# Four-layer graph network on one Trainium2 core: in the third layer, DMA transposes in place of TensorE's, tiles shared out anew between ScalarE and VectorE, and the projection on the edge direction on GpSimd

## The chip, the cores and the metric

One Trainium2 chip, one of its cores. The metric is the device time of one execution in microseconds, median of three runs.

## The reference

12,500 nodes with 32 features, 200,000 edges sorted by destination, four layers one after another: an edge perceptron with a maximum over the edges of a node, an attention layer, a tensor-product layer, and two graph convolutions. The change is in the third (the tensor product). Per edge it computes, with `W1` 10 x 16 and `W2` 16 x 896:

```python
xs = concat(x[src, :8], x[dst, :8])                       # 16 scalars
xv = concat(x[src, 8:].reshape(8, 3), x[dst, 8:].reshape(8, 3))   # 16 vectors
n  = edge_vec / norm(edge_vec);  y1, y2 = harmonics of n
h  = sqrt(2) * relu(emb @ W1 / sqrt(10))                  # 16 hidden
w  = (h @ W2 / 4).reshape(7, 16, 8)
s, g = sums over u of xs[u] * w[..] and (xv[u] . y1) * w[..]
v  = sums over u of xs[u] * y1 * w, xv[u] * w, and xv[u] * y2 * w
out = segment_sum([tanh(s), tanh(g) * v] * gain * edge_weight, dst)
```

`xv . n`, one number for each of the 16 vectors, is the projection on the edge direction.

## The kernel before

Edges lie on 128 partitions, 1568 on each (`J`), in 28 chunks of 56 columns (`NCH`, `JC`). Chunks alternate between two halves of the buffers (`b`). In the third layer a chunk has 14 steps (`NG`) of four columns (`G`), so the layer has 392 steps; eight columns (`V`, two steps) are one unit of the split, seven units a chunk. Every engine has its own function `step2(i, b, c, s)` (step `s` of chunk `c`), which `steps` calls in order: the order of the work is written out by hand in these functions, and engines meet through semaphores only.

What happens to a chunk:

- SyncE (`body2`, before L450) loads the destination rows (`dst_rows`, 896 KB) and the ten edge features (280 KB in rows of 40 bytes), the source indices, and stores the scanned rows of an earlier chunk. It waits for `spread_done2` and `split2`.
- GpSimd gathers 56 times 128 source rows by index (`take_rows`; L482 is the line of the gather), five in each of the first twelve steps, for the chunk after the running one.
- VectorE spreads the destination rows over the edges by 32 scans (`spread_part`, L1183, in steps 0 to 3), and in step 11 projects the next chunk's vectors on the edge direction (`project`: three products L1472, two sums L1477 and L1480, each on 896 elements).
- The 96 features of an edge are split into high, middle and low bf16 parts: ScalarE copies the high part (`split_high`), GpSimd subtracts (`split_rest`, L577), ScalarE copies the middle part (`split_mid`), GpSimd subtracts again (`split_low`, L584), which lets semaphore `split2` rise. The copies of ScalarE all have line L605.
- TensorE transposes the parts, twelve 128 x 128 blocks a step, into PSUM banks 0 and 1 (L923); ScalarE copies them to `tz` in SBUF in two copies (L605).
- TensorE multiplies each of the four columns of a step with the weights: four matmuls for vectors and hidden values (L944), two for scalars (L949). The 768 + 16 results of a column are a tile of two banks of `y`. There are three such places in PSUM; columns 0 and 2 share one: `place = (0, 1, 0, 2)`.
- ScalarE applies relu to the 16 hidden values of each column (`relu2`, L754). VectorE multiplies columns 0 to 2 with them (`product`, L1486); ScalarE multiplies column 3 in 16 instructions (L744). VectorE sums over the 16 hidden values, two columns in one reduce (`sum_pair`, L1496).
- A chunk later ScalarE takes tanh (`tanh2`, L760) and VectorE combines (`combine2`, steps 4 to 6, L1447 to L1458) and scans over edges (`segment_part`, steps 7 and 8, L1158).

Matmuls, relus, products and sums of a step run one step behind its transposes (`behind`, lag 1). ScalarE's order in a step is: relu 0 and 1, the two copies of the turned blocks, relu 2, one half of a split (high in even, middle in odd steps), relu 3, the 16 products of column 3. TensorE's is: columns 0 and 1, twelve transposes of the next step, columns 2 and 3. VectorE's is: product 0, sum of the last pair of the step before, products 1 and 2, sum of the first pair, then what is due by step number. GpSimd's is: five gathers, one half of a split.

## Time and profile before

| | us |
|---|---|
| median of 3 runs | 11578.35 |
| lowest, highest | 11568.02, 11596.62 |
| the profiled execution | 11589.63 |
| its span | 11587.8 |
| busy in the span: TensorE, VectorE | 7813.8, 7190.8 |
| busy in the span: ScalarE, GpSimd | 3470.4, 8259.0 |
| mean granted TensorE clock, of full | 0.829 |

PE is TensorE (PEld its weight loads), DVE VectorE, ACT ScalarE, POOL GpSimd, SP SyncE; a q behind a name means the engine's queue. A group of instructions reads: line, engine, operation, output <- input, shapes, count | busy us, mean ns of one | idle us before them and what ended it. Busy times are of the instructions' own spans, which can overlap by a tenth or two of a microsecond on one engine. Times of the timeline are from the start of the span.

### The profile page before, as it was taken

Reading aid. Unit: us, or ns where it says so; the run is one execution under the profiler, and the core shown is the slowest. Engines: PE = TensorE matmul, PEld = TensorE weight load, DVE = VectorE, ACT = ScalarE, POOL = GpSimd, SP = SyncE. Lnnn points to the kernel's source line nnn. Section 1 sums busy time; section 2 is a strip of 40 time slices with the busy share of each in tenths; the row PEclk is TensorE's granted clock in tenths of the full one; section 3 lists DMA queues with packets and bytes.
Section 4 is the critical chain, followed back from the end, with each engine's and each line's share of the span. In section 5 each row is a group of like instructions: output and inputs, shape, how many; then the busy total and the mean of one; then the engine's idle time right before and its main releaser. Section 6 shows DMA issues by size and latency. Waiting matters only on the chain.

```text
span 11587.8 us, 134976 instructions
## 1 busy us (share of the span) xinstructions
PE 7813.8 (67%) x40912; PEld 4336.1 (37%) x40912; DVE 7190.8 (62%) x12427; ACT 3470.4 (30%) x11176; POOL 8259.0 (71%) x8210
## 2 busy tenths in 40 slices
PE   2289999528888812666666666663877775877772
PEld 2245555314444401333333333331444442444441
DVE  9622332236666643999999999994555552655553
ACT  0034433200000003777777777770000001000000
POOL 6777777577777767767767676746777775777776
PEclk9966666569999956999999999996988885988886
DMA  3135444211111111111111111101111111111111
GB/s 126 16 51 69 62 61 61 36 21 32 31 31 32 34 36 23 24 31 24 30 25 29 26 24 31 24 19 29 30 30 30 30 30 27 30 30 30 30 30 27
DMA packets 909217, 402.55 MB, mean 35 GB/s; under 512 B 752361, under 2 KB 879606, under 8 KB 908525
## 3 DMA queue, kind: packets, MB, share of 16 engines
q1 hardware_dynamic: 658730, 269.24, 10.7%
q0 software_dynamic: 250048, 128.35, 7.8%
q8 instruction: 168, 2.75, 0.1%
q14 instruction: 271, 2.22, 0.1%
HBM read 227.06 MB, written 169.99 MB: 34 GB/s over the span
## 4 chain that ended last, share of the span: by engine, by line
POOL 51%; issue 22%; DVE 15%; PE 5%; ACT 5%; DMA 1%; DVEq 1%; ACTq 0%; POOLq 0%; SPq 0%
POOL zin L482 32%; POOL ea L482 6%; ACT prod L744 4%; POOL fetched L482 4%; DVE prod L1486 3%; DVE att L1496 3%; DVE fetched L1496 3%; PE psum L944 3%; POOL spread L487 3%; POOL dst_rows L482 2%; POOL att L482 2%; POOL qtemp L482 2%; DVE zout L1158 2%; DVE zin L1183 1%; PE psum L949 1%
## 5 line engine op out<-in xcount | busy, mean ns | idle before, releaser
L482 POOL DMA_INDIRECT zin<-table,idx x5432 | 5311.0, 978 | 1695.8 <-issue 1580.6
L887 PE MATMUL psum<-zin,dst_rows 128*128 128x448 bf16 (+1 forms) x17640 | 3715.2, 368 | 1016.9 <-DVE dst_rows L1278 1013.7
L887 PEld LDWEIGHTS psum<-zin,dst_rows 128*128 128x128 bf16 x17640 | 1743.4, 100 | 2728.1 <-DVE dst_rows L1278 1073.1
L944 PE MATMUL psum<-wz,tz 128*128 128x400 bf16 x6272 | 1484.1, 364 | 1131.6 <-DVE prod L1486 1126.9
L638 ACT ACTIVATE dst_rows<-ident,rest 128x128 f32<-128x128 f32 x843 | 337.9, 401 | 4179.4 <-PE psum L878 4179.4
L744 ACT ACTIVATE prod<-psum,hid 128x48 f32<-128x48 f32 x6272 | 1262.2, 391 | 100.8 <-PE psum L949 81.2
L944 PEld LDWEIGHTS psum<-wz,tz 128*128 128x128 bf16 x6272 | 597.6, 104 | 1750.0 <-DVE prod L1486 1262.6
L1486 DVE TENSOR_TENSOR prod<-psum,hid 128x768 f32<-128x768 f32 x1176 | 1082.5, 948 | 224.1 <-ACT hid L754 188.5
L1289 DVE TENSOR_TENSOR hid<-psum,dst_rows 128x448 f32<-128x448 f32 (+1 forms) x840 | 526.3, 627 | 982.7 <-PE psum L887 982.7
L605 ACT ACTIVATE tz<-psum 128x512 bf16<-128x512 bf16 (+4 forms) x1205 | 857.3, 759 | 755.7 <-PE psum L853 411.8
L1278 DVE TENSOR_TENSOR dst_rows<-psum,part_row 128x896 bf16<-128x896 f32 x843 | 909.2, 1078 | 16.7 <-DVE carry L1324 10.0
L482 POOL DMA_INDIRECT ea<-table,src_idx x728 | 688.9, 946 | 221.9 <-issue 221.9
L1317 DVE TENSOR_TENSOR_SCAN zout<-psum,carry,zin 128x56 f32<-128x56 f32 (+1 forms) x1792 | 425.4, 312 | 659.4 <-DMA zin<-table,idx 659.4
L949 PE MATMUL psum<-wz,tz 128*128 128x384 bf16 x3136 | 833.6, 350 | 0.0
L1293 DVE TENSOR_REDUCE zin<-hid 128x32 f32<-128x448 f32 (+1 forms) x840 | 792.9, 944 | 28.8
L867 PEld LDWEIGHTS psum<-w,hid 64*128 64x128 f32 x3136 | 577.1, 274 | 474.2 <-issue 463.7
L1496 DVE TENSOR_REDUCE fetched<-prod 128x96 f32<-128x1536 f32 x392 | 683.0, 1742 | 0.6 <-ACT prod L744 0.6
L1496 DVE TENSOR_REDUCE att<-prod 128x96 f32<-128x1536 f32 x392 | 683.0, 1742 | 0.0
L860 PE MATMUL psum<-tz,w 96*64 96x512 f32 x784 | 644.5, 918 | 0.3 <-ACT tz L605 0.3
L867 PE MATMUL psum<-w,hid 64*128 64x32 f32 x3136 | 622.8, 354 | 0.0
L482 POOL DMA_INDIRECT fetched<-rows,end_idx x500 | 502.2, 1004 | 157.8 <-issue 150.8
L577 POOL TENSOR_TENSOR rest<-zin,ea 128x768 f32<-128x768 f32 x196 | 323.9, 1652 | 368.0 <-ACT ea L605 365.7
(268 smaller groups left out, 7762.3 us busy)
## 6 DMA issues: line engine op xcount, KB each, us to landing
rows<-zout SPq DMA_DIRECT2D x112, 896.0 KB, 3.9
zin<-table,idx POOLq DMA_INDIRECT x5432
rows<-zout SPq DMA_DIRECT2D x28, 952.0 KB, 3.9
spread<-ea SPq DMA_DIRECT2D x33, 784.0 KB
zin<-in_a SPq DMA_DIRECT2D x28, 896.0 KB, 10.7
zin<-spread SPq DMA_DIRECT2D x28, 896.0 KB, 16.8
dst_rows<-spread SPq DMA_DIRECT2D x28, 896.0 KB
ea<-table,src_idx POOLq DMA_INDIRECT x728
```

Source lines behind the costliest of these rows:

```text
L482: return pool.indirect_dma_start(out=dst, out_offset=None, in_=src, in_offset=bass.IndirectOffsetOnAxis(ap=index, axis=0))
L605: return act.activation(dst, src, ACT.Copy)
L744: ins = act.activation(by_hidden[0][:, :, :, k], by_hidden[1][:, :, :, k], ACT.Copy, scale=hid[:, 0, 48 + k:49 + k])
L860: pe.matmul(bank[2 + g % 2][0:64, :], w01[:, :], tz[0:ZW, g % 2, 0:512], start=True, stop=True).then_inc(sem("hidden0"), 1)
L867: ins = pe.matmul(bank[4 + g % 2][:, j * F:(j + 1) * F], hid[0:64, g % 2, j * P:(j + 1) * P], w02[:, :], start=True, stop=True)
L887: ins = pe.matmul(picked_p[odd][:, 0:n], hot_rows[odd][:, way, :], thirds(k)[third][:, way, :], start=(way == 0 and third == 0), stop=(way ...
L944: ins = pe.matmul(y[:, place[j], 1, 0:NB], rows_[1 + r], wz[q][:, NA + r * NB:NA + (r + 1) * NB], start=(r == 0 and q == 0), stop=(r == 1 ...
L949: ins = pe.matmul(y[:, place[j], 0, 0:NA], rows_[0], wz[q][:, 0:NA], start=(q == 0), stop=(q == 1))
L1278: tt(hot_rows[odd], shown_p[odd].unsqueeze(1).broadcast_to([P, WAYS, P]), part_row[:, :].unsqueeze(2).broadcast_to([P, WAYS, P]), ALU.is_equal
L1293: dve.tensor_reduce(zrow(b, table_w[k])[:, POOLED + r, 0:w], line.rearrange("p v w -> p w v"), AX.X, ALU.add).then_inc(sem(f"chosen_row{k} ...
L1486: tt(prod[:, j].rearrange("p (a o k) -> p a o k", a=2, k=16), y[:, place[j], :, 0:NA].rearrange("p a (o k) -> p a o k", k=16), hid[:, 0, 1 ...
L1496: dve.tensor_reduce(eo[b][:, G * g + 2 * q:G * g + 2 * q + 2, :].rearrange("p j w -> p (j w)"), prod[:, 2 * q:2 * q + 2].rearrange("p j (o ...
```

## The change

- **Transposes.** SyncE issues one DMA transpose a step (`turn`): twelve blocks of 128 x 128 bf16, 393 KB, from `parts` to `tz`, both in SBUF. It waits for the split of the unit (`split2`, in even steps) and for the tiles of the step two before (`column2`), which frees the buffer. TensorE's transposes and ScalarE's copies of them are gone, and TensorE waits for the DMA's semaphore. SyncE's loads and stores are put between the transposes: store of the chunk before in step 11, indices in step 2, edge features and destination rows for the chunk after the next in step 12.
- **Places.** PSUM banks 0 and 1 become a fourth place for `y`, one for each column. `prod` has six places instead of four.
- **Tiles.** Relu runs on two columns at a time, twice a step, with two buffers of `hid`. In odd steps ScalarE scales columns 2 and 3 (32 instructions), in even steps column 3 (16); VectorE multiplies two or three columns. ScalarE's order in a step is: two relus, the scaled tiles, one half of a split (now middle in even, high in odd steps, each a step earlier than before against the tiles). TensorE and ScalarE have no lag of a step any more.
- **Projection.** It goes from VectorE to GpSimd in four quarters of 14 columns, five operations of 224 elements each, in steps 5, 7, 9 and 10, each behind a wait for its quarter of the gathers and two waits for its own results.
- **Gathers.** Four in each of the fourteen steps instead of five in twelve; they run four steps further ahead, so the first sixteen of a chunk are issued in the last four steps of the chunk two before it.

The diff, cut to its core:

```diff
-TAKES = 5
+TAKES = 4
+AHEAD = 4
+QUARTER = JC // 4
...
-        prod = prod_f[:, 0:4 * 768].rearrange("p (b w) -> p b w", b=4)
+        prod = prod_f[:, 0:6 * 768].rearrange("p (b w) -> p b w", b=6)
...
-        y = psum[:, 2 * 512:8 * 512].rearrange("p (j a w) -> p j a w", j=3, a=2)
-        place = (0, 1, 0, 2)
+        y = psum[:, :].rearrange("p (j a w) -> p j a w", j=4, a=2)
...
         def next_split(b, c, s):
-            v = s // 2 + 1
-            return (b, c, v) if v < NV else (1 - b, c + 1, 0)
+            v = (s + 3) // 2
+            return (b, c, v) if v < NV else (1 - b, c + 1, v - NV)
...
+            def turn(i, b, c, s):
+                n = c * NG + s
+                if s % 2 == 0:
+                    hold(sp, sem("split2"), c * NV + s // 2 + 1)
+                if not (isinstance(n, int) and n < 2):
+                    hold(sp, sem("column2"), G * (n - 1))
+                blocks = 3 * G * (s % 2)
+                sp.dma_start_transpose(
+                    tz_b[:, s % 2].rearrange("p j s e -> p (j s) e"),
+                    parts[:, (b + s // 2) % 2, blocks:blocks + 3 * G].rearrange("p j k f -> p (j k f)")
+                    ).then_inc(sem(f"transposed2_{s % 2}"), 16)
+                if s == 11 and not (isinstance(c, int) and c == 0):
+                    store_rows(2, i if b else i - 1, 1 - b, c - 1)
...
+                if s == 2:
+                    load_idx(2, b, c + 2)
+                if s == 12:
+                    load_a10(b, c + 2)
+                    load_dst_rows(c + 2)
...
+            def project(i, b, c, quarter):
...
+                hold(pool, sem(f"gathered2_{b}_{quarter}"), 16 * QUARTER * (i + 1))
+                if quarter == 0:
+                    hold(pool, sem("spread_done2"), c + 1)
+                    hold(pool, sem(f"loaded2_{b}"), 16 * (i + 1))
+                for k in range(3):
...
+                    ins = pool.tensor_tensor((q, *temp)[k], both, along_k.unsqueeze(2).unsqueeze(3).broadcast_to(
+                        [P, QUARTER, 2, 8]), ALU.mult)
+                ins.then_inc(sem("q_steps2"), 1)
+                hold(pool, sem("q_steps2"), 2 * n + 1)
+                pool.tensor_tensor(q, q, temp[0], ALU.add).then_inc(sem("q_steps2"), 1)
+                hold(pool, sem("q_steps2"), 2 * n + 2)
+                pool.tensor_tensor(q, q, temp[1], ALU.add).then_inc(sem("ready2"), 1)
...
             def step2(i, b, c, s):
-                if s < -(-JC // TAKES) and not (isinstance(c, int) and c >= NCH - 1):
-                    take_rows(i if b == 0 else i + 1, 1 - b, c + 1, TAKES * s, TAKES * (s + 1))
+                if s < NG - AHEAD:
+                    if not (isinstance(c, int) and c >= NCH - 1):
+                        take_rows(i if b == 0 else i + 1, 1 - b, c + 1, TAKES * (s + AHEAD), TAKES * (s + AHEAD + 1))
+                elif not (isinstance(c, int) and c >= NCH - 2):
+                    if s == NG - AHEAD:
+                        hold(pool, sem("split_rest"), NV * (c + 1))
+                    take_rows(i + 1, b, c + 2, TAKES * (s + AHEAD - NG), TAKES * (s + AHEAD - NG + 1))
                 if nxt := next_split(b, c, s):
-                    (split_rest if s % 2 == 0 else split_low)(*nxt)
+                    (split_rest if s % 2 else split_low)(*nxt)
+                if s in (5, 7, 9, 10) and not (isinstance(c, int) and c >= NCH - 1):
+                    project(i if b == 0 else i + 1, 1 - b, c + 1, (5, 7, 9, 10).index(s))
...
             def step2(i, b, c, s):
...
+                n = c * NG + s
+                for pair in range(2):
+                    relu2(n, s, pair)
+                act.wait_ge(sem("relu2"), 2 * n + 2)
+                after(act, sem("summed2"), 2 * n - 2)
+                if s % 2:
+                    scale_tile(s, 2)
+                scale_tile(s, 3)
+                if nxt := next_split(b, c, s):
+                    (split_high if s % 2 else split_mid)(*nxt)
...
             def step2(i, b, c, s):
...
+                pe.wait_ge(sem(f"transposed2_{s % 2}"), 16 * (NG // 2 * c + s // 2 + 1))
+                for j in range(G):
                     if j == 3:
-                        after(pe, sem("act_product2"), m)
+                        after(pe, sem("act_product2"), n)
+                    elif j == 2 and s % 2 == 0:
+                        after(pe, sem("act_wide2"), NG // 2 * c + s // 2)
                     else:
-                        after(pe, sem("product2"), 3 * m + (0, -1, 1)[j])
+                        after(pe, sem("product2"), done - (3 if s % 2 else 2) + j + 1)
...
-                    product(n, 0)
+                    product(n, g, 0)
...
-                    product(n, 1)
-                    after(dve, sem("summed2"), 2 * n)
-                    product(n, 2)
-                    sum_pair(n, bb, g, 0)
+                    product(n, g, 1)
+                    if g % 2 == 0:
+                        product(n, g, 2)
+                    sum_pair(cc, bb, g, 0)
...
-                if s == 11 and not last:
-                    for part in range(3):
-                        project(ni, nb, c + 1, part)
```

## Rows read from the trace of the kernel before

**Rows 1.** The page's slices, 40 of 290 us each: VectorE's busy tenths.
```profile
DVE  9622332236666643999999999994555552655553
```
**Rows 2.** Timeline of SyncE's queue: start us, us; stores of scanned rows, two chunks apart.
```profile
4707.24 0.36 SPq L381 DMA_DIRECT2D rows<-zout  x1
...
4943.05 0.36 SPq L381 DMA_DIRECT2D rows<-zout  x1
```
**Rows 3.** Window: length; busy PE, PEld, DVE, ACT, POOL; clock, DMA share, GB/s.
```profile
4600.00:7600.00 3000.00, 1962.77 (x12744) 1103.67 (x12744) 2809.73 (x3801) 2220.00 (x8172) 2072.44 (x1763) 0.92 0.14 27
```
**Rows 4.** Waits of VectorE, ScalarE, GpSimd, 4600 to 7600: us, times, longest us.
```profile
DVE prod L1486 <- ACT hid L754: 170.6, 116, 2.6
...
ACT hid L754 <- PE psum L944: 562.3, 423, 4.9
...
POOL rest L577 <- ACT ea L605: 306.5, 70, 10.9
...
POOL ea L584 <- ACT ea L605: 220.6, 52, 5.6
```
**Rows 5.** Groups by line, 4300 to 8400 us, which holds the whole third layer.
```profile
L744 ACT ACTIVATE prod<-psum,hid 128x48 f32<-128x48 f32 x6272 | 1262.2, 391 | 100.8 <-PE psum L949 81.2 <-ACT hid L754 18.9
...
L605 ACT ACTIVATE tz<-psum 128x1024 bf16<-128x1024 bf16 (+1 forms) x786 | 608.7, 847 | 153.6 <-PE psum L923 133.9 <-PE psum L822 17.8
...
L577 POOL TENSOR_TENSOR rest<-zin,ea 128x768 f32<-128x768 f32 x196 | 323.9, 1652 | 368.0 <-ACT ea L605 365.7
...
L605 ACT ACTIVATE ea<-zin 128x1536 bf16<-128x1536 f32 x196 | 291.0, 1485 | 207.9 <-DVE zin L1480 207.9
L754 ACT ACTIVATE hid<-psum 128x16 f32<-128x16 f32 x1568 | 289.8, 242 | 622.7 <-PE psum L944 606.9 <-issue 4.4
...
L605 ACT ACTIVATE ea<-rest 128x768 bf16<-128x768 f32 x196 | 165.0, 842 | 1.8 <-POOL rest L577 1.8
...
L1472 DVE TENSOR_TENSOR qtemp<-zin,ea 128x896 f32<-128x896 f32 x56 | 58.5, 1087 | 0.0
...
L1477 DVE TENSOR_TENSOR zin<-zin,qtemp 128x896 f32<-128x896 f32 x28 | 30.6, 1092 | 1.0
...
L1472 DVE TENSOR_TENSOR zin<-zin,ea 128x896 f32<-128x896 f32 x28 | 30.3, 1084 | 69.4 <-issue 69.4
```
**Rows 6.** Groups by line of GpSimd, 4600 to 7600 us: the gathers.
```profile
L482 POOL DMA_INDIRECT zin<-table,idx x1409 | 1488.6, 1056 | 396.0 <-issue 353.7 <-POOL ea L584 16.4 <-ACT ea L605 16.1
```
**Rows 7.** Timeline of all engines, 5021 to 5025 us: pace of products and tiles.
```profile
5021.30 1.81 DVE L1486 TENSOR_TENSOR prod<-psum,hid 128x768 f32<-128x768 f32 x2
...
5023.03 1.74 DVE L1496 TENSOR_REDUCE att<-prod 128x96 f32<-128x1536 f32 x1
...
5023.17 0.85 PE L944 MATMUL psum<-wz,tz 128*128 128x400 bf16 x4 [1.21 <-DVE prod L1486]
...
5024.18 0.84 PE L944 MATMUL psum<-wz,tz 128*128 128x400 bf16 x4
```
**Rows 8.** DMA issues, 4600 to 7600 us: count, KB each, median us to landing.
```profile
rows<-zout SPq DMA_DIRECT2D x25, 896.0 KB, 4.2
...
zin<-in_a SPq DMA_DIRECT2D x26, 280.0 KB, 6.4
```
**Rows 9.** DMA of 4943 to 4955 us, then 4962 to 4974: packets, MB, share.
```profile
q1 hardware_dynamic: 288, 1.84, 41.4%
...
q1 hardware_dynamic: 7328, 0.32, 43.6%
```
**Rows 10.** Stretches of 4 us around an idle TensorE: busy us, then granted clock.
```profile
4967.00:4971.00 4.00, 0.41 (x2) 0.23 (x3) 3.93 (x5) 0.20 (x1) 0.00 (x0) 0.61 1.04 60
4971.00:4975.00 4.00, 4.00 (x15) 1.87 (x14) 4.00 (x4) 2.04 (x4) 1.01 (x1) 0.54 0.00 0
```
**Rows 11.** Timeline of 4429 to 4439 us: scans on VectorE, a gather beside them.
```profile
4429.88 7.33 DVE L1183 TENSOR_TENSOR_SCAN zin<-pen,carry_in,dst_rows 128x56 f32<-128x56 bf16 x32 [124.04 <-DMA dst_rows<-spread]
...
4432.47 5.54 POOL L482 DMA_INDIRECT zin<-table,idx  x1 [0.30 <-issue]
```

More of the change, by code:

```diff
@@ L448, in body2 @@
                              ).then_inc(sem(f"loaded2_{b}"), 16)
-                if not isinstance(i, int):
-                    store_rows(2, i - 1, b, c - 2)
-            chunks(sp, body2)
-            store_rows(2, HALF - 1, 0, NCH - 2)
+            for b in range(2):
+                load_idx(2, b, b)
+                load_a10(b, b)
+            sp.wait_ge(sem("spread"), 16 * NT * 3)
+            load_dst_rows(0)
+            load_dst_rows(1)
+            def turn(i, b, c, s):
[11 more added lines that the diff above has]
+                    store_rows(2, i if b else i - 1, 1 - b, c - 1)
+                if isinstance(c, int) and c >= NCH - 2:
+                    return
+                if s == 2:
[3 more added lines that the diff above has]
+                    load_dst_rows(c + 2)
+            steps(sp, turn, 0)
             store_rows(2, HALF - 1, 1, NCH - 1)
@@ L926, in step2 @@
-                if at:
-                    columns(at, 1)
-            def columns(at, half):
-                _, _, cc, g = at
-                m = cc * NG + g
-                if half == 0:
-                    pe.wait_ge(sem("transposed_copied2"), m + 1)
-                for j in range(2 * half, 2 * half + 2):
+                n, done = c * NG + s, vector_products(c, s)
+                pe.wait_ge(sem(f"transposed2_{s % 2}"), 16 * (NG // 2 * c + s // 2 + 1))
+                for j in range(G):
@@ L1527, in _ @@
                 spread_part(2, 0, 0, 0, zrow(0, ZW), pen, part)
-            for part in range(3):
-                project(0, 0, 0, part)
             steps(dve, step2, 1)
-            sum_pair(NCH * NG - 1, 1, NG - 1, 1)
+            sum_pair(NCH - 1, 1, NG - 1, 1)
             for part in range(3):
```

167 lines of the change are left out of this document (67 added, 100 removed).

## The prediction

> **What bounds the kernel now.** I read the slices first, to find the stage that the diff touches, then one window inside it, the waits there, the costliest groups and last the order of single instructions. In the slices VectorE stands at nine tenths from slice 17 to 27 [rows 1]: that is the third layer. It holds 392 steps (28 chunks of 14) and lasts 118 us a chunk: two stores of scanned rows, two chunks apart, are issued 235.8 us apart [rows 2]. In 3000 us of it VectorE is busy 2810, ScalarE 2220, GpSimd 2072, TensorE 1963 [rows 3]. So VectorE is nearest to full (94%), and what is left of its time is waiting for ScalarE's relu: 170.6 us [rows 4], 6.7 a chunk. GpSimd's 2072 deceives: it issues gathers, and 396.0 / 1409 = 0.28 us of issue lies before each [rows 6]. It truly waits only where a half of the split waits for ScalarE, 306.5 + 220.6 us [rows 4], 20.8 a chunk; the other 97.3 us it cannot give up. ScalarE's own waits are for TensorE (562.3 us), whose tiles wait for products. It is a ring of engines, each nearly full, not one bound engine.
>
> **What the change takes off.** VectorE: products fall from 3 to 2.5 a step. Two in a row take 1.81 us and the next instruction starts 1.73 after their start [rows 7], so 0.87 each: 7 x 0.87 = 6.1 us a chunk. The projection's five instructions are 58.5 + 30.6 + 30.6 + 30.3 = 150 us over 28 chunks [rows 5]: 5.4. VectorE's 110.5 us of work become 99.0. TensorE loses twelve transposes a step, which nothing now waits for long. ScalarE loses the copies of the turned tiles, 608.7 / 28 = 21.7 us, and half its relus (56 to 28, at 289.8 / 1568 = 0.19 [rows 5]: 5.3), and gets seven more scaled tiles at 3.0: +21. (1262.2 / 392 is 3.2 us for the sixteen instructions of a tile [rows 5]; the last 0.2 of it lies under the next instruction.) Its 2220 / 3000 x 118 = 87 us become about 81.
>
> **What it puts on GpSimd.** Twenty operations on 224 elements a chunk. No row shows a GpSimd operation of this shape. The nearest is the split's, 768 elements in 1.652 us [rows 5]: by size alone 0.48, and I take 0.55 with a start cost, 0.40 as the low end and 1.1 as the high one (rows of eight elements and broadcasts at twice the price per element). With two waits for its own results, 0.35 together, a quarter is 5 x 0.55 + 0.35 = 3.1 us; four are 12.4. GpSimd then has 97.3 + 12.4 = 109.7 us, more than VectorE. It also loses slack: the quarters stand in steps 5, 7, 9 and 10, and it can't work ahead there, since each half of a split waits for ScalarE, and cannot make up later what it loses there.
>
> **The new ring.** The transposes go to SyncE's DMA queue, and a new loop closes over four steps: high part (ScalarE, end of step 2v-3), rest 1.65 and low part 1.65 [rows 5] with four gathers between them at (1488.6 + 396.0) / 1409 = 1.34 [rows 6], 5.3 (GpSimd), transpose L, four tiles at 1.0, as one begins at 5023.17 and the next at 5024.18 [rows 7] (TensorE), relu 0.2, one scaled tile 3.0, mid part 0.8, two relus 0.4, two scaled tiles 6.2, high part 1.4, hand-overs 0.1 each, 0.8. The sum is 25.4 + L for four steps. The high and mid parts are 291.0 / 196 = 1.48 and 165.0 / 196 = 0.84 [rows 5].
>
> L is not in the trace: 128 x 1536 bf16, 393 KB, SBUF to SBUF. The nearest rows are a store of 896 KB, 4.2 us from issue to landing, and the 280 KB of short rows, 6.4 us [rows 8]. A row of a block here is 256 bytes, between the two, so between 2.5 (a third of the store's data, with the same fixed part) and 8 (many short pieces, in order behind others). I take 4.2. The Trainium skill's page "DMA: Bandwidth & Descriptors" (Latency and other measured facts) gives 261 GB/s for such transposes. An estimate by that page: 1.5 us of data, so L near 3.5 with a fixed part, and the sum would be 1.4 us a chunk lower.
>
> **Two costs that come with it.** First, the transposes share SyncE's queue with loads. Step 12 now puts the 280 KB of short rows and the 896 KB of destination rows ahead of the next transposes. The first kept the engines 43.6% of 12 us busy, 5.2; store and destination rows together 41.4%, 5.0 [rows 9], so some 7.5 us stand ahead of one transpose. One step's period is its cover; I count 3.3 (ends 0 and 7.5). Second, the clock. With the twelve transposes gone, TensorE is idle from its fourth tile to the arrival of the next transpose. Where it idled for 3.6 of 4 us, the granted clock was 0.61 of full, and in the next 4 us 0.54 [rows 10]: all but the lower level, 1.2 of 2.4 GHz, at which a tile takes twice as long. If the first two tiles of each even step are cold, that is 7 x 2.0 = 14 us a chunk; before, the clock was 0.92 over the stage [rows 3]. I take 5 (ends 0 and 14).
>
> **Sum.** Steps 5 to 10 go by GpSimd: six steps at 97.3 / 14 = 6.95 plus four quarters, 41.7 + 12.4 = 54.1. The other eight go by the loop: (25.4 + 4.2) / 4 = 7.4, 59.2. With 3.3 and 5.0 the chunk is 121.6 us, 3.6 over 118; 28 of them cost 101. The start costs 13 more: chunk 0's projection on GpSimd is 12.4 instead of 5.4 behind the first 56 gathers, and twenty gathers (sixteen more ahead of the steps) go before the low part that step 2 needs, some 6 of it uncovered. VectorE's relief buys nothing: its 99 us lie under this. At nothing stand the destination rows' load (two steps, 15 us, lie between its issue and the scans that need it; if they don't cover it, up to 5 us a chunk), the stores in step 11 (nobody needs them for a chunk), the index loads (a chunk ahead) and the six product buffers instead of four, which let ScalarE run a step ahead of the reduces; the ring above already lets it. SyncE's other waits queue behind a late low part: the transposes, the two loads and the store. None is nearer than the transposes, and TensorE waits for those. The profiled execution took 11589.6 us; +114 gives 11,704. It stands 11 above the median of the three runs, so the forecast is **11,690 us**. About 0.3%, 35 us, is what a measurement here can tell from no change.
>
> **Rivals.** *Faster: the transposes are short and warm.* If L is 2.5, loads hide, the clock stays and a quarter is 2.35, the ring gives 51.1 + 55.8 = 106.9, below the next floor. That floor is ScalarE and VectorE: ScalarE has 12.0 us per two steps, plus 2.3 in which its second relu of the odd step waits (the product that frees its tile ends 4.3 after the first relu, two tiles take 2.0 more, and ScalarE's even step is done after 4.0); steps 9 to 13 then take 35.8. VectorE has 2.5 products at 0.87 and two sums at 1.74 - 0.08 [rows 7], 5.5 a step, and of its 99.0 another 22 us of scans and combining in steps 0 to 8: 9 x 5.5 + 22 + 2 of waits = 73.5. The chunk is 109.3: -244 + 13, 11,350 us. For it speaks that VectorE is the fullest engine now; against it, that L must be under 2.4 if loads and clock cost what I count. Half of it would give 11,470.
>
> *Slow transposes.* L is 8: the eight steps take 66.8, the cold tiles come in every even step (14), and the chunk is 54.1 + 66.8 + 3.3 + 14 = 138: 12,150 us. For it: short pieces took 6.4 us for less data [rows 8].
>
> *GpSimd is the bound.* At 1.1 us an operation a quarter is 5.85, +11 a chunk: 12,000 us. It would also be held up by VectorE: while a burst of scans ran from 4429.88 to 4437.2, a gather issued at 4432.47 took 5.54 us [rows 11], where the mean is 1.06 [rows 6]. GpSimd's added operations fall in steps 5, 7, 9, 10, in part beside combining and scans. The Trainium skill's page "SBUF — State Buffer" says that VectorE with two SBUF inputs and GpSimd hold a shared pair of ports exclusively (section SBUF: two separate sides); by that page the added operations are blocked, and block the scans, in whole instructions. The stretched gather agrees.
>
> *Nothing moves:* gain on VectorE and the longer ring cancel, 11,543 to 11,613.
>
> **Chances.** Forecast (slower, 11,615 to 11,900) 0.38; faster 0.27; nothing moves 0.10; slow transposes 0.15; GpSimd 0.10. The range reaches from 11,430, short of the fast rival's full gain, to 12,100, most of the two slow ones. Faster 0.27, same 0.10, slower 0.63.
>
> **What would show it.** Right: a chunk near 121.6 us between stores; TensorE's waits before a step's first tile put down to a DMA into the turned rows, some 30 us a chunk; VectorE waiting for relu more than 6.7; GpSimd's wait for the high part at 10 to 18; the granted clock under 0.92. Wrong: the transposes land under 2.4 us or the new operations are near 0.4, with VectorE at 95% or more of a shorter chunk; or TensorE hardly waits for the DMA. L, the price of a GpSimd operation and the clock are each read from one row.

## The result, and the profile after

The changed kernel takes 11,846.65 us (median of 4 runs, 11,833.67 to 11,863.51) against 11,587.49 of the kernel before (4 runs, 11,568.02 to 11,608.02): ratio 1.0224, 95% interval 1.0200 to 1.0248. It is slower, as forecast, but by 259 us; the forecast of 11,690 lies 103 above the same median. The profiled execution took 11,839.71, 250 more than that of before; its span is 11,837.7 at a mean clock of 0.801.

The timeline of SyncE's queue, first and last of the 23 stores of scanned rows between 4600 and 7600 us; 22 chunks lie between them:

```profile
4722.10 0.72 SPq L388 DMA_DIRECT2D rows<-zout  x1
...
7532.43 0.67 SPq L388 DMA_DIRECT2D rows<-zout  x1
```

A chunk takes 2810.3 / 22 = 127.7 us. The same count before gives 118.6 (25 stores, 4707.24 to 7554.12), and 9.1 x 28 = 255 us is the size of the whole difference. From TensorE's first tile to its last, the third layer takes 3565.0 us, before 3303.4. Of these 261.6 more the first chunk has 18.4 (131.6 against 113.2), so the start costs some 9 us beyond the 9.1 of every chunk. Against that, the other layers took some 14 us less in this execution.

The same window as [rows 3] (length; busy PE, PEld, DVE, ACT, POOL; clock, DMA share, GB/s), then its waits, which answer to [rows 4]:

```profile
4600.00:7600.00 3000.00, 1737.60 (x7903) 846.02 (x7902) 2484.19 (x3253) 2032.57 (x8899) 2169.78 (x2115) 0.81 0.37 68
```

```profile
PE psum L986 <- DMA tz<-ea: 1011.2, 177, 11.2
ACT hid L816 <- PE psum L990: 914.3, 503, 7.4
DVE prod L1504 <- ACT hid L816: 479.8, 141, 9.2
POOL rest L610 <- ACT ea L676: 338.3, 110, 7.3
...
PE psum L986 <- DVE prod L1504: 222.3, 198, 6.4
...
POOL ea L617 <- ACT ea L676: 85.9, 83, 4.2
```

TensorE, VectorE and ScalarE have more idle time a chunk than before (GpSimd has not: 35.3 us against 36.7), and VectorE, then 94% busy, is at 83%. A new wait stands first: TensorE for the DMA into the turned rows, 43 us a chunk in this window. Behind it ScalarE's wait for tiles has grown from 562.3 to 914.3 [rows 4], and VectorE's for relu from 170.6 to 479.8. The queue of SyncE itself tells where the lateness comes from, in the same window (L271 is the line at which a wait on a semaphore is issued):

```profile
SPq L271 <- POOL ea L617: 2067.6, 156, 18.7
```

SyncE stands for two thirds of the time before a transpose and waits for the low half of a split. So most transposes aren't queued behind each other or behind loads; with TensorE waiting for them, this says that they start late because GpSimd's low half (L617) is late. The length of SyncE's own wait is no measure of that: it is 1915.9 us even in the mended order below, which is 213 us faster.

Groups by line, 4300 to 8600 us, as in [rows 5]:

```profile
L986 PE MATMUL psum<-wz,tz 128*128 128x400 bf16 x6272 | 1631.9, 392 | 1866.8 <-DMA tz<-ea 1561.8 <-DVE prod L1504 265.9 <-ACT prod L809 37.5
...
L990 PE MATMUL psum<-wz,tz 128*128 128x384 bf16 x3136 | 898.6, 373 | 0.0
...
L676 ACT ACTIVATE ea<-zin 128x1536 bf16<-128x1536 f32 x196 | 336.2, 1716 | 228.8 <-POOL zin L645 228.8
...
L639 POOL TENSOR_TENSOR qtemp<-zin,ea 128x224 f32<-128x224 f32 x224 | 122.6, 568 | 0.0
...
L645 POOL TENSOR_TENSOR zin<-zin,qtemp 128x224 f32<-128x224 f32 x112 | 74.7, 667 | 18.9 <-POOL zin L643 17.6
L643 POOL TENSOR_TENSOR zin<-zin,qtemp 128x224 f32<-128x224 f32 x112 | 74.6, 666 | 18.9 <-POOL qtemp L639 17.6
...
L639 POOL TENSOR_TENSOR zin<-zin,ea 128x224 f32<-128x224 f32 x112 | 64.5, 576 | 0.3
```

GpSimd's five operations on 224 elements take 0.57 three times and 0.67 twice, 336.4 / 112 = 3.0 us a quarter, and two waits of 0.17 make it 3.35. Of TensorE's 1561.8 us of idleness before a DMA, 373.3 are the one wait before the layer's first tile, while the first rows are gathered (before the change 371.5 lie between the last matmul of the layer ahead and the first tile); the rest is 1188.5 / 28 = 42 us a chunk, as in the window. The high copy of ScalarE seems longer (1.72 against 1.48), but as I read it nothing has slowed: it now follows a scaled tile and begins while that tile's last instructions still run (on the timeline below it begins at 5559.83, and the tiles ahead of it end at 5560.22), so part of its span is cover.

One pair of steps on the timeline of all engines, 5552 to 5578 us (brackets: idle before and what ended it). In this pair the low half waits for ScalarE's middle copy:

```profile
5559.61 1.51 PE L986 MATMUL psum<-wz,tz 128*128 128x400 bf16 x4 [6.01 <-DMA tz<-ea]
...
5559.83 1.73 ACT L676 ACTIVATE ea<-zin 128x1536 bf16<-128x1536 f32 x1
...
5561.56 1.52 PE L986 MATMUL psum<-wz,tz 128*128 128x400 bf16 x4
...
5565.75 3.22 ACT L809 ACTIVATE prod<-psum,hid 128x48 f32<-128x48 f32 x16
...
5568.69 0.96 ACT L676 ACTIVATE ea<-rest 128x768 bf16<-128x768 f32 x1
...
5569.83 1.65 POOL L617 TENSOR_TENSOR ea<-rest,ea 128x768 bf16<-128x768 f32 x1 [0.58 <-ACT ea L676]
...
5571.73 3.75 SPq L472 DMA_TRANSPOSE tz<-ea  x2
...
5576.01 1.00 PE L986 MATMUL psum<-wz,tz 128*128 128x400 bf16 x4 [3.45 <-DMA tz<-ea]
```

Read it as a chain of starts: the DMA lets TensorE begin an even step at 5559.61 after 6 us of idleness; the first two tiles take 1.95 and 1.67 to the next one's start instead of 1.0; four tiles later ScalarE has its second relu, scales one tile (3.2), and only then copies the middle part (5568.69); GpSimd subtracts (5569.83); SyncE issues the two transposes of the next unit (5571.73); the first lands 4.3 us later and TensorE begins the next even step at 5576.01. That is 16.4 us for two steps.

This pair is one of the shorter ones. Counted in the trace over chunks 2 to 24, a pair takes 18.3 us in the mean, from 16.1 to 23.5, and the slowest is the one that begins with step 6: 21.5 in the mean, 18.2 before the change. The next pair is such a one (5576.01 to 5597.38, 21.4 us). On the timeline of all engines from 5584 to 5598 us:

```profile
5584.96 0.66 POOL L645 TENSOR_TENSOR zin<-zin,qtemp 128x224 f32<-128x224 f32 x1 [0.18 <-POOL zin L643]
...
5585.16 0.96 ACT L676 ACTIVATE ea<-rest 128x768 bf16<-128x768 f32 x1
...
5591.15 1.65 POOL L617 TENSOR_TENSOR ea<-rest,ea 128x768 bf16<-128x768 f32 x1
...
5597.38 0.84 PE L986 MATMUL psum<-wz,tz 128*128 128x400 bf16 x2 [10.02 <-DMA tz<-ea]
```

Here the middle copy ends at 5586.12, and the low half begins 5.0 us later, at 5591.15: GpSimd came to its four gathers only behind the quarter of the projection, whose last operation is L645. So two things hold the low half up by turns. By medians over the same chunks it begins 0.2 us behind the middle copy for the units that TensorE uses in steps 0, 4 and 6, and directly behind a gather, with the middle copy ready for 0.4 to 5.1 us, for those of steps 2, 8, 10 and 12. In all seven TensorE begins 4.4 to 4.9 us after the low half ends.

### The profile page after: what moved, and what is told of

The parts are those of the page before. It is cut to its first block, busy times and chain, and to the rows that moved or that the text cites. A ratio compares the mean times of both kernels' runs of the same rounds, so it can differ in the third digit from the quotient of the medians.

```text
span 11837.7 us, 126447 instructions
## 1 busy us (share of the span) xinstructions
PE 7624.0 (64%) x36208; PEld 4072.2 (34%) x36208; DVE 7029.9 (59%) x12091; ACT 3438.2 (29%) x12744; POOL 8559.8 (72%) x8770
## 4 chain that ended last, share of the span: by engine, by line
POOL 54%; issue 20%; DVE 7%; ACT 7%; PE 6%; DMA 4%; SPq 1%; POOLq 0%; DVEq 0%; ACTq 0%
POOL zin L515 33%; POOL ea L515 6%; ACT prod L809 5%; POOL fetched L515 4%; PE psum L986 4%; DMA tz<-ea 3%; POOL spread L520 2%; POOL dst_rows L515 2%; POOL att L515 2%; POOL qtemp L515 2%; DVE prod L1504 2%; PE psum L990 2%; DVE fetched L1521 1%; DVE att L1521 1%; ACT ea L676 1%
## 5 line engine op out<-in xcount | busy, mean ns | idle before, releaser
L986 PE MATMUL psum<-wz,tz 128*128 128x400 bf16 x6272 | 1631.9, 392 | 1866.8 <-DMA tz<-ea 1561.8
L809 ACT ACTIVATE prod<-psum,hid 128x48 f32<-128x48 f32 x9408 | 1865.2, 436 | 39.8 <-issue 0.8
L986 PEld LDWEIGHTS psum<-wz,tz 128*128 128x128 bf16 x6272 | 657.5, 112 | 2613.4 <-issue 1648.4
L1504 DVE TENSOR_TENSOR prod<-psum,hid 128x768 f32<-128x768 f32 x980 | 912.6, 948 | 679.3 <-ACT hid L816 667.7
L990 PE MATMUL psum<-wz,tz 128*128 128x384 bf16 x3136 | 898.6, 373 | 0.0
L930 PEld LDWEIGHTS psum<-w,hid 64*128 64x128 f32 x3136 | 540.9, 258 | 441.3 <-issue 428.3
L923 PE MATMUL psum<-tz,w 96*64 96x512 f32 x784 | 607.6, 868 | 0.0
L930 PE MATMUL psum<-w,hid 64*128 64x32 f32 x3136 | 585.6, 339 | 0.0
L1224 DVE TENSOR_TENSOR_SCAN zin<-psum,carry_in,zin 128x56 f32<-128x56 f32 (+1 forms) x896 | 204.6, 309 | 614.0 <-DMA zin<-spread 614.0
```

The costliest lines, as they stand in the source:

```text
L809: ins = act.activation(to[:, :, :, k], of[:, :, :, k], ACT.Copy, scale=hid[:, g % 2, 16 * j + k:16 * j + k + 1])
L923: pe.matmul(bank[2 + g % 2][0:64, :], w01[:, :], tz[0:ZW, g % 2, 0:512], start=True, stop=True).then_inc(sem("hidden0"), 1)
L930: ins = pe.matmul(bank[4 + g % 2][:, j * F:(j + 1) * F], hid[0:64, g % 2, j * P:(j + 1) * P], w02[:, :], start=True, stop=True)
L986: pe.matmul(y[:, j, 1, 0:NB], rows_[1 + r], wz[q][:, NA + r * NB:NA + (r + 1) * NB], start=(r == 0 and q == 0), stop=(r == 1 and q == 1))
L990: ins = pe.matmul(y[:, j, 0, 0:NA], rows_[0], wz[q][:, 0:NA], start=(q == 0), stop=(q == 1))
L1504: tt(prod[:, product_place(g, j)].rearrange("p (a o k) -> p a o k", a=2, k=16), y[:, j, :, 0:NA].rearrange("p a (o k) -> p a o k", k=16), ...
```

## The experiments

Ratios are to the kernel before, run on the same chip in the same session, with 95% intervals; "against the changed kernel" is the difference of two ratios times 11,587 us, and since each interval reaches some 25 us to either side, a difference under about 35 is not told from nothing. Chunks are counted from the stores as above.

**The projection's place.** It stands in odd steps, behind the subtraction of one half and ahead of the gathers and the low half of the next step. In even steps it would stand behind the low half.

```diff
-                if s in (5, 7, 9, 10) and not (...):
+                if s in (4, 6, 8, 10) and not (...):
```

> The four quarters of the projection are moved from steps 5, 7, 9, 10 to steps 4, 6, 8, 10, behind the low half of a split instead of the high one's remainder; the work is the same. Theory 'place': in the changed kernel the quarters of steps 5, 7, 9 (3.3 us each) stand between rest and low half, on the way to the next transposes; moved behind the low half, they fall into GpSimd's wait for the high part. Three of them off the ring: 10 us a chunk less, 28 chunks, 11,847 - 280 = about 11,570. Rival 'work': GpSimd's total of 110 us a chunk sets the pace of steps 5 to 10, wherever the quarters stand: no change within 40 us, 11,810 to 11,890.

Measured 1.0206 (1.0185 to 1.0228), 21 us less than the changed kernel, chunk 126.7. The projection's place alone is not the cause.

**No projection at all** (the five operations of a quarter are left out and the semaphore is raised by itself, so `xv . n` is missing from the result):

> The projection's twenty operations a chunk are left out, with their waits; only the semaphore is raised (the 16 projected numbers keep what the buffer held). 'Place' and 'work' both say: all of GpSimd's added 13.5 us a chunk goes, of which the ring sees about 10 to 12, so 11,847 - 300 = about 11,550. Rival 'transposes set the pace everywhere': GpSimd's projection hides, less than 60 us gained.

1.0168 (1.0139 to 1.0197), 65 us less, chunk 125.7. Its 12 us a chunk on GpSimd gave back 2. GpSimd's wait for the high part rose from 338.3 to this in the same window:

```profile
POOL rest L610 <- ACT ea L665: 548.1, 154, 8.7
```

What the engine no longer computes, it waits. The steps 4 to 9, which hold the first three quarters, took 52.4 us instead of 56.1.

**Filling matmuls, 28 and 12.** Before each even step TensorE multiplies into a place of PSUM that the next tile overwrites.

```diff
+                if s % 2 == 0 and not (isinstance(c, int) and c == 0 and s == 0):
+                    after(pe, sem("product2"), done - 1)
+                    for _ in range(28):
+                        pe.matmul(y[:, 0, 0, 0:NA], ident_b[:, :], wz[0][:, 0:NA], start=True, stop=True)
```

> Ahead of each even step, once the first tile is free, TensorE makes 28 matmuls of 384 columns whose results are overwritten, 4.6 us of work at full clock in the gap of 4 to 11 us before the transposes land. Theory 'clock': the first two tiles of an even step run at 1.2 GHz because TensorE stood idle; kept busy it stays at 2.4 GHz, the granted clock over the stage rises from 0.81 to 0.93 or more, the first two tiles fall from 1.95 to 1.0 us each, and 7 x 1.8 = 12 us a chunk go, 11,847 - 300 = about 11,550. Rival 'the clock is a symptom': the ring is closed elsewhere (GpSimd, DMA), the clock rises and the time falls by less than 60 us.

> As e3, with 12 filling matmuls (2.0 us at full clock) instead of 28. Theory 'clock': the gap of 4 to 8 us is filled enough that TensorE is idle less than 4 us at a time; the granted clock rises from 0.81 to about 0.87 and 3 to 6 us a chunk go, 11,847 - 80 to - 170. Rival 'symptom': cold tiles are covered by later waits; within 30 us of 11,847.

With 28 the kernel took 1.0318 (1.0298 to 1.0338), 109 us more than the changed one; with 12, 1.0282 (1.0262 to 1.0301), 67 more. The clock did rise, in the window from 4600 to 7600, first with 28, then with 12:

```profile
4600.00:7600.00 3000.00, 2284.37 (x12034) 1218.44 (x12032) 2433.80 (x3138) 1954.61 (x8583) 2094.80 (x2030) 0.91 0.38 66
```

```profile
4600.00:7600.00 3000.00, 2038.59 (x9720) 1012.41 (x9720) 2455.73 (x3206) 2001.71 (x8771) 2139.09 (x2087) 0.86 0.38 67
```

The fillers wait for a product that frees their place and then stand in TensorE's order ahead of the real tiles. On the timeline of the run with 28:

```profile
5515.28 3.76 SPq L472 DMA_TRANSPOSE tz<-ea  x2
...
5517.09 4.71 PE L978 MATMUL psum<-wz,ident_b 128*128 128x384 bf16 x28
...
5521.64 0.84 PE L990 MATMUL psum<-wz,tz 128*128 128x400 bf16 x4
```

The transpose issued at 5515.28 would be there by 5519.6, 4.3 later, and the fillers end at 5521.8; the tile behind them is warm and late. So the two runs show that the granted clock rises when TensorE is kept busy (0.81 to 0.86 and 0.91), and that this price for it is too high; what a warm clock alone is worth, they don't show. A bound from the rows: L986 and L990 are busy (1631.9 + 898.6) / 392 = 6.46 us a step, and the same two lines before 1484.1 + 833.6, 5.91. That is 0.55 a step, at most 7.7 a chunk if none of it is covered.

**The short rows' load**, one column of 56 from the third chunk on (the features of the first two chunks are used again):

```diff
+                n = JC if isinstance(c, int) and c < 2 else 1
-                sp.dma_start(zrow(b, ZW)[:, :, ZA:ZE], ...
+                sp.dma_start(zrow(b, ZW)[:, 0:n, ZA:ZE], ...
```

> From chunk 2 on the load of the ten edge features (280 KB in rows of 40 bytes) is cut to one column of 56; the rest of the buffer keeps the features of chunks 0 and 1. Theory 'queue': the transpose of step 13 lands 5 us later behind it; in part covered, it costs 2 to 4 us a chunk, so 60 to 110 us less. Rival: covered wholly by the step it has to spare, less than 30 us.

1.0202 (1.0176 to 1.0229), 25 us less, chunk 126.5, which is not told from nothing. The load is all but covered. The destination rows' load stands in step 12 too and holds SyncE's queue for 4.05 us (5378.76 to 5382.81) ahead of the next transpose; no run takes it away. The pair of steps 12 and 13 takes 17.0 us in the mean, less than the mean of all pairs, so it doesn't look like the place of the loss.

**ScalarE's order.** The middle copy between the two relus of an even step; the high copy between the two scaled tiles of an odd step:

```diff
                 for pair in range(2):
                     relu2(n, s, pair)
+                    if pair == 0 and nxt and s % 2 == 0:
+                        split_mid(*nxt)
```

```diff
                 if s % 2:
                     scale_tile(s, 2)
+                    if nxt:
+                        split_high(*nxt)
                 scale_tile(s, 3)
```

> ScalarE's middle copy in even steps goes ahead of the scaled tile, between the two relus; nothing else. Theory 'two-step ring': from one even step's first tile to the next one's the path is four tiles 5.8 (two of them cold), relu 0.3, scaled tile 3.0, middle copy 1.0, low half 1.8, transposes 4.5, 16.4 us together, as the trace after shows for three pairs in a row. With the middle copy ahead, scaled tile and second relu leave this path: up to 3 us a pair, 7 pairs, so 11,847 - 300 or more, until another ring binds. Rival 'four-step ring' (the one of the prediction, through the high copy at the end of the odd step): the same work stands between high copy and high copy, no change within 50 us.

> ScalarE's high copy in odd steps goes between the two scaled tiles instead of behind them; nothing else. Theory 'four-step ring': the high copy starts 3 us earlier, GpSimd's remainder and its four gathers with it, the low half is no longer late: 3 us for each of up to 7 pairs, halved as the ring closes over two pairs, 11,847 - 150 to - 300. Rival 'two-step ring': the high copy is not on the path that binds, no change within 50 us.

The first alone: 1.0247 (1.0223 to 1.0270), 27 us more than the changed kernel, chunk 128.3. The second alone: 1.0201 (1.0179 to 1.0223), 27 less, 126.3. The loop of two steps that the first timeline above shows is 3.2 us shorter with the early middle copy, and the kernel gained nothing: my theory that this loop alone sets the time fell. The pair that begins with step 2 fell from 17.2 to 15.1 us, and those of steps 0, 4 and 6 rose by 1.0 to 1.4; the low half now begins directly behind a gather in all seven. The waits of GpSimd in the same window show why, e5_mid first, then e6_high:

```profile
POOL rest L610 <- ACT ea L676: 445.6, 112, 7.0
```

```profile
POOL ea L617 <- ACT ea L676: 235.9, 97, 4.4
POOL rest L610 <- ACT ea L676: 114.7, 59, 4.0
```

With the middle copy early, the subtraction before it waits for the high copy instead (445.6 against 338.3), and the low half waits no longer. With the high copy early, it is the low half that waits for the middle copy (235.9 against 85.9). Each edit moves the wait to the other half.

**The edits together.** High copy and projection (e9_evenhigh); all three (e7_midhigh); both copies with the projection left in odd steps (e13_mh_odd).

> The projection in steps 4, 6, 8, 10 and the high copy between the two scaled tiles, without the move of the middle copy. Alone they brought 22 and 32 us, all three together 210. Theory 'GpSimd's turn': the low half is late because GpSimd does high remainder, projection and four gathers in a row after a late high copy; the two moves together free it, and the middle copy adds little: 11,847 - 150 to - 210. Rival 'middle copy': all gain needs it ahead of the scaled tile, as in the three together: 11,847 - 30 to - 80.

> Both moves of ScalarE's copies and the projection in steps 4, 6, 8, 10. If both rings bind by turns, only both moves together bring the full gain: about 8 us a chunk, 11,847 - 230 = 11,620 or less, near the kernel before. If the order of ScalarE's work does not matter and transposes plus cold tiles set the pace, the result is that of the projection's move alone, 11,825.

> Middle copy between the relus and high copy between the scaled tiles, the projection left in steps 5, 7, 9, 10 as in the changed kernel. If ScalarE's order is the cause, the two moves alone bring most of the 210 us that the three brought: 11,640 to 11,700. If the projection's place is needed with them (its 3.3 us between remainder and low half), 11,720 to 11,800.

The pair: 1.0168 (1.0150 to 1.0187), 65 us less. All three: 1.0040 (1.0026 to 1.0054), 213 us less, chunk 119.6. The copies without the projection's move: 1.0171 (1.0154 to 1.0188), 61 less, so that move is worth some 150 us here, against 21 by itself. The eighth combination, middle copy and projection, was not run. Waits with all three, in the same window:

```profile
PE psum L989 <- DVE prod L1507: 499.6, 324, 7.1
PE psum L989 <- DMA tz<-ea: 333.3, 123, 5.6
POOL rest L610 <- ACT ea L676: 194.1, 122, 4.3
```

TensorE's wait for the DMA has fallen from 1011.2 to a third, and VectorE's products hold it up more than transposes. The granted clock rose only from 0.81 to 0.84.

**The landing of a transpose.** In the loop each DMA turns three of its twelve blocks, so that columns 1 to 3 of a step keep old data; once from the changed kernel, once from the version with all three edits.

```diff
+                few = 3 * G if isinstance(c, int) else 3
-                    tz_b[:, s % 2].rearrange("p j s e -> p (j s) e"),
-                    parts[:, (b + s // 2) % 2, blocks:blocks + 3 * G].rearrange("p j k f -> p (j k f)")
+                    tz_b[:, s % 2].rearrange("p j s e -> p (j s) e")[:, 0:few],
+                    parts[:, (b + s // 2) % 2, blocks:blocks + few].rearrange("p j k f -> p (j k f)")
```

> In the loop over chunks 2 to 25 each transpose moves 3 of its 12 blocks (columns 1 to 3 of a step keep old data); the DMA's data part falls from 1.8 to about 0.5 us and SyncE's part with it, so L from 4.3 to near 2.7. Theory 'L stands in the ring once for two steps': 7 x 1.6 = 11 us a chunk, and less idleness keeps tiles warm on top, 11,847 - 300 to - 450. Rival 'once for four steps' (the prediction's sum): 5.6 us a chunk, 11,847 - 140. Rival 'the fixed part is all': no change.

> The three moves together, and 3 of 12 blocks in each transpose (columns 1 to 3 of a step keep old data), L from 4.3 to about 2.9. In the unordered kernel this brought 70 us, 1.8 us a chunk for each us of L. Theory 'the transposes are off the ring once the halves are in time': less than 40 us. Rival 'they are what is left on it': 11,636 - 100 or more.

1.0169 (1.0144 to 1.0194), chunk 125.0, 64 us less than the changed kernel; and 0.9986 (0.9973 to 0.9999), chunk 117.2, 63 less than e7_midhigh. The timeline of e8_few shows a landing of 2.9 us, from 5504.27 to 5507.13, where it was 4.3:

```profile
5504.27 1.18 SPq L473 DMA_TRANSPOSE tz<-ea  x1
```

1.4 us less a landing, seven times a chunk, is 9.8 us if nothing covers it; 2.7 and 2.4 came back. By the prediction's loop, where a landing stands once in four steps in eight of the fourteen, it is 8 x 1.4 / 4 = 2.8: this term of the sum agrees. Even so shortened, and with the order mended, the kernel only just passes the kernel before.

**VectorE's relief.** The projection back on VectorE, in step 10 of the mended version (e10_dveproj); and the reverse, the kernel before with nothing but the projection moved to GpSimd, in steps 5, 7, 9 and 11 (e11_projonly).

```diff
-                if s in (4, 6, 8, 10) and not (...):
-                    project(...)
...
+                if s == 10 and not last:
+                    for part in range(3):
+                        project(ni, nb, c + 1, part)
```

> As the three moves together, and the projection back on VectorE in one piece in step 10, behind the sums. GpSimd's 12 us of operations a chunk go, VectorE gets 5.4 back: 98 and 109 us of needed work. Theory 'GpSimd is the fullest in the reordered kernel' (its waits for ScalarE are only 8 us a chunk there): 2 to 4 us a chunk less, 11,636 - 60 to - 110, faster than the kernel before by 0 to 0.5%. Rival 'VectorE's own ring': it gains nothing or loses, 11,636 to 11,700.

> The kernel before, with one part of the change alone: the projection on GpSimd in four quarters, in steps 5, 7, 9, 11 behind the low halves; TensorE's transposes, ScalarE's and VectorE's tiles as before. VectorE is fullest there and loses 5.4 us of work and 2.5 of waiting a chunk; GpSimd has 20.8 us of waits, takes 12. Theory: most of VectorE's relief shows, 11,588 - 100 to - 200. Rival 'GpSimd's pieces delay the halves of the split here too': 0 to + 60.

1.0027 (1.0016 to 1.0039) against 1.0040: the same within the intervals, wherever the projection runs. The kernel before with that part alone: 1.0004 (0.9995 to 1.0014), chunk 119.1: nothing gained, nothing lost. Its window and the wait that came in:

```profile
4600.00:7600.00 3000.00, 1941.02 (x12684) 1099.79 (x12684) 2755.53 (x3663) 2197.99 (x8134) 2363.08 (x2272) 0.92 0.13 27
```

```profile
PE psum L955 <- POOL ea L585: 106.9, 30, 5.6
```

VectorE is busy 54 us less in 3000, 1.7 us a chunk and not 5.4, as its scans grew longer (last section), and the time stayed: its wait for relu rose from 170.6 to 192.4, and TensorE's transposes now wait 106.9 us for the low half on GpSimd.

**Two transposes a step**, six blocks each with a semaphore of its own, in e10_dveproj:

```diff
+                for half in range(2):
+                    at = blocks + 6 * half
...
-                pe.wait_ge(sem(f"transposed2_{s % 2}"), ...)
+                    if j % 2 == 0:
+                        pe.wait_ge(sem(f"transposed2_{s % 2}_{j // 2}"), ...)
```

> On e10 (three moves, projection on VectorE): each step's transposes in two DMAs of six blocks, a semaphore each, and TensorE starts on columns 0 and 1 after the first. The data part ahead of the first tile falls from 1.8 to 0.9 us; SyncE issues two instructions of 1.3 us a step instead of one of 1.4. Theory 'the time to the first tile is on the ring' (e12: 2.4 us a chunk for 1.4 us of L): 11,623 - 30 to - 60, level with the kernel before. Rival 'SyncE and the fixed parts eat it': 11,610 to 11,700.

1.0023 (1.0011 to 1.0034) against 1.0027. TensorE's wait for the DMA halved, and its other waits took the place, e10_dveproj first:

```profile
PE psum L958 <- DVE prod L1499: 488.4, 344, 6.2
PE psum L958 <- DMA tz<-ea: 259.3, 102, 4.6
```

```profile
PE psum L962 <- DVE prod L1503: 569.6, 415, 4.8
PE psum L962 <- DMA tz<-ea: 119.6, 70, 3.0
```

## Why the direction was right and the size wrong

**Term by term.**

| | forecast | measured |
|---|---|---|
| landing of a transpose, us | 4.2 | 4.3 |
| a quarter of the projection on GpSimd | 3.1 | 3.35 |
| six steps (forecast for 5 to 10, measured as 4 to 9) | 54.1 | 56.1 |
| VectorE waits for relu, us a chunk | over 6.7 | 20.4 |
| GpSimd waits for the high part, us a chunk | 10 to 18 | 14.4 |
| granted clock in the stage | under 0.92 | 0.81 |
| VectorE's relief | worth nothing | nothing (e10, e11) |
| VectorE's work, us a chunk | 99.0 | 105.7 |
| TensorE waits for the DMA, us a chunk | about 30 | 43 |
| the eight other steps, with loads and clock | 67.5 | 71.6 |
| the start | +13 us | +11 (2 before the first tile, 9 in chunk 0) |

The steps are counted from the starts of TensorE's even steps in the traces, as means over chunks 2 to 24; 20.4, 14.4, 43 and 105.7 are from the window, times 127.7 / 3000. The rivals with fast transposes, with a landing of 8 us and with 1.1 us for an operation of GpSimd fell to the first two rows.

**The step that failed is the sum**: "Steps 5 to 10 go by GpSimd", "the other eight go by the loop". It lets each stretch go by one engine's work or by one loop, and comes to 121.6 us a chunk where 127.7 were measured. It failed in two places. First, its ring. "(25.4 + 4.2) / 4 = 7.4": with 3.3 for the loads and 5.0 for the cold clock that is 67.5 / 8 = 8.4 a step, and 71.6 / 8 = 8.95 were measured. I had written down one loop, of four steps, through the high copy. There is a second one, of two steps, through the middle copy: tiles, relu, a scaled tile, middle copy, low half, transpose, tiles. With warm tiles it takes 4.0 + 0.2 + 3.0 + 0.8 + 1.65 + 4.2 and hand-overs of 0.5, 14.4, or 7.2 a step, just under the 7.4, which is why it did not show in a sum that takes the longest. In the pair shown it takes 16.4, 8.2 a step, with two cold tiles 0.95 and 0.67 longer on it. The mean pair takes 18.3, 9.1 a step, so this loop isn't all of it either: in steps 2, 8, 10 and 12 the low half stands behind GpSimd's own gathers, and these in part behind a quarter of the projection. Shortening the loop through the middle copy alone did not help (e5_mid), and for the one through the high copy the 27 us are not told from nothing (e6_high). As I read it, loops that are nearly equal add to each other, since whichever is late in one step holds the next. That they take turns is what the traces show; that they add is argued from it and from the table below.

Second, the steps that were to go by GpSimd. The forecast is only 2.0 us low there, and that is luck: if GpSimd's work set their time, they would fall by 9.7 us without the projection, to the ring's 44.4 (six steps at 7.4), but they fell by 3.7, to 52.4 (steps 4 to 9 of e2_noproj, which lose three quarters, 10.1 us). So the terms were summed as if each stood on one path, and taken away singly most gave back little of what I had charged: the projection 65 us of 347 (12.4 x 28; 272 with the ring taking over), the short rows' load 25 us, not told from nothing, of the 92 for both loads (3.3 x 28). The landing is the exception: 64 us came back for 1.4 us of it, where the sum has 2.8 x 28 = 78. And no one order is to blame either: the three moves gave −21, +27 and −27 us one by one, and −213 together. The table shows what each does to three waits of the loop, in us of the window from 4600 to 7600:

| | chunk, us | TensorE for DMA | subtraction for high copy | low half for middle copy |
|---|---|---|---|---|
| changed kernel | 127.7 | 1011.2 | 338.3 | 85.9 |
| projection in even steps | 126.7 | 671.2 | 286.0 | 85.4 |
| middle copy early | 128.3 | 900.9 | 445.6 | none |
| high copy early | 126.3 | 731.7 | 114.7 | 235.9 |
| projection and high copy | 125.5 | 646.0 | 42.2 | 293.3 |
| both copies | 125.1 | 515.0 | 308.2 | none |
| all three | 119.6 | 333.3 | 194.1 | none |

The low half needs three things in a row from engines that work in a fixed order: the high copy, the subtraction and the gathers (with a quarter of the projection between them in steps 5, 7 and 9), and the middle copy. An edit that hastens one of them finds the next still late. Only when all have moved does the low half come early enough for a landing of 4.3 us. That the order of these three accounts for 213 of the 259 us is shown; how it divides among them can't be said, as their effects don't add, and that it acts by the low half's lateness rests on the waits. It is an order of work that the forecast took for given: it charged the new operations and not the slack that the order had left for them.

**Still open.** The three moves were not tried in the kernel before, which may hold some of the same gain. VectorE's work was forecast 6.7 us a chunk too low, and 4.3 of that are longer scans, 567 us over the layer against 448 before (last section); what they cost was not tested. The price of the cold clock lies between nothing and 7.7 us a chunk; no run here changed the clock alone. The mended kernel still takes 46 us more than the kernel before: 1.0 us a chunk, and 8 more in the first one. Every engine has slack in it, and the runs with a shorter or a split landing moved 2.4 us and nothing; what its last loop is was not found.

## What to carry to other kernels

When a transfer replaces work of an engine inside a loop, write down every loop that closes over it, also those within a few per cent of the longest, and ask of each producer ahead of it in which place of its engine's fixed order it stands; here the order was worth 213 us, and a landing 1.4 of 4.3 us shorter 64. A term that is removed alone and gives back little has not been shown to be harmless: its cover may be another wait of the same loop, so try edits in pairs and all together before judging one. And an engine that is fullest in the profile need not be the bound while it still waits: with or without the 5.4 us a chunk of the projection on VectorE, the mended kernel took the same time. A move can also give back less than it takes off: in the kernel before, VectorE's busy time fell by 1.7 of the 5.4.

## What the runs showed of the hardware

**The transposes.** The queue's instruction takes 1.4 us of SyncE itself, where a store of more than twice the data takes 0.6 (timeline of SyncE in the changed kernel):

```profile
5362.69 0.64 SPq L388 DMA_DIRECT2D rows<-zout  x1
...
5376.14 1.42 SPq L472 DMA_TRANSPOSE tz<-ea  x1
```

The data go at some 195 GB/s, in windows of one microsecond of the changed kernel:

```profile
5573.00:5574.00 1.00, 0.00 (x0) 0.00 (x0) 1.00 (x2) 1.00 (x6) 1.00 (x1) 1.00 1.08 199
...
5575.00:5576.00 1.00, 0.00 (x0) 0.00 (x0) 1.00 (x2) 1.00 (x7) 0.69 (x2) 1.00 0.96 187
```

The DMA engines are full there (share 0.96 to 1.08), and 393 KB take 2.0 us, which leaves 2.3 of a landing. The pair of landings, 4.3 with twelve blocks and 2.9 with three, gives nearly the same: 295 KB in 1.4 us, 210 GB/s, and by it 2.4 us that don't depend on the size. The Trainium skill's page "DMA: Bandwidth & Descriptors" (Latency and other measured facts) gives 261 GB/s; here it was less, and the measured rate decides.

**The clock.** After 6.0 us of idleness TensorE's first two tiles took 1.95 and 1.67 us to the next start, where 1.0 is the pace. The granted clock around them, in windows of 4 us:

```profile
5554.00:5558.00 4.00, 0.00 (x0) 0.00 (x0) 3.74 (x10) 4.00 (x23) 3.24 (x4) 0.76 0.46 83
5558.00:5562.00 4.00, 2.39 (x8) 1.12 (x9) 3.85 (x3) 4.00 (x14) 1.73 (x3) 0.50 0.68 130
5562.00:5566.00 4.00, 3.40 (x18) 1.62 (x16) 3.34 (x5) 1.05 (x5) 3.55 (x3) 0.88 0.02 5
```

0.50 is the lower level, 1.2 of 2.4 GHz; by the third window most of the full clock is granted again.

**VectorE beside GpSimd.** Scans of VectorE that share no data with GpSimd's subtractions and projection take longer beside them. The segment scans by groups, 4300 to 8400 us, in the kernel before and then with its projection moved (e11_projonly); last, 4300 to 8600 us, the changed kernel without any projection (e2_noproj):

```profile
L1158 DVE TENSOR_TENSOR_SCAN zout<-keep,carry,zout 128x56 f32<-128x56 f32 x768 | 180.8, 314 | 0.0
```

```profile
L1190 DVE TENSOR_TENSOR_SCAN zout<-keep,carry,zout 128x56 f32<-128x56 f32 x768 | 246.0, 395 | 0.0
```

```profile
L1188 DVE TENSOR_TENSOR_SCAN zout<-keep,carry,zout 128x56 f32<-128x56 f32 x768 | 232.0, 379 | 0.0
```

395 ns against 314 is 81 x 768 / 28 = 2.2 us a chunk, over a third of the 5.4 of which VectorE was relieved. But the third row has no projection on GpSimd and 379 ns: the subtractions of the split do it too, once they fall beside the scans. In that run three scans in a row, 0.9 us of work at their usual length, took 2.91 while the low half ran from 5342.60 to 5344.25 (timeline of all engines, 5342.2 to 5344.6 us):

```profile
5341.94 2.91 DVE L1188 TENSOR_TENSOR_SCAN zout<-keep,carry,zout 128x56 f32<-128x56 f32 x3
```

Scans that meet neither a subtraction nor the projection took 309 to 313 ns in the mean in these three runs and in the changed kernel, so the length comes from the few that stand while an operation of GpSimd runs. The Trainium skill's page "SBUF — State Buffer" (SBUF: two separate sides) says that a VectorE instruction with two SBUF inputs and a GpSimd one that reads SBUF exclude each other for a whole instruction; these scans agree.
